# One layer of sparse attention gated by a mixture of experts: two batches' shared expert moved to the last stage, one shift moved from VectorE to DMA, two orders changed

**Trace summary.** How to read it: one execution, slowest core, us unless ns; L and a number is a source line. 1 busy time by engine, 2 the same in 40 slices (tenths; PEclk the granted TensorE clock), 3 DMA queues, 4 the chain that set the end, 5 groups by cost and what they waited for, 6 DMA issues and landing times.

```text
span 537.6 us, 7211 instructions
## 1 busy us (share of the span) xinstructions
PE 451.2 (84%) x2138; PEld 353.4 (66%) x2138; DVE 433.4 (81%) x519; ACT 228.5 (42%) x550; POOL 295.1 (55%) x219
## 2 busy tenths in 40 slices
PE   0699987898988999999999988997997808299495
PEld 0588857785566888888788866886886604154152
DVE  4999479969950999869749998798789999929951
ACT  0245556643324555556555525553553411133121
POOL 2220006560532558887888888878887941530560
PEclk9999998999999999999999998999999977779888
DMA  8856517365446539935995499569937967998952
GB/s 297 278 222 191 168 39 232 102 176 138 142 145 211 158 106 251 247 114 164 256 241 168 142 257 246 152 182 263 242 96 224 259 191 268 260 303 280 322 205 76
DMA packets 45790, 107.72 MB, mean 200 GB/s; under 512 B 7031, under 2 KB 23672, under 8 KB 44731
## 3 DMA queue, kind: packets, MB, share of 16 engines
q1 hardware_dynamic: 39035, 89.71, 57.0%
q0 software_dynamic: 6720, 17.58, 11.8%
HBM read 35.95 MB, written 21.76 MB: 107 GB/s over the span
## 4 chain that ended last, share of the span: by engine, by line
PE 49%; DVE 19%; DMA 8%; POOL 8%; issue 7%; ACT 4%; SPq 4%; POOLq 0%; DVEq 0%; ACTq 0%
PE bank_d L933 16%; PE bank_d L942 11%; PE bank_d L1003 5%; DMA w_e<-shared 4%; DVE sco L845 3%; PE q_ps L942 3%; POOL acc L564 3%; PE bank_d L931 2%; POOL routed L568 2%; POOL xs L534 2%; DVE acc L908 2%; DVE kslot L840 2%; PE bank_d L938 2%; DMA xs<-normalised,reads 2%; SPq L458 2%
## 5 line engine op out<-in xcount | busy, mean ns | idle before, releaser
L564 POOL TENSOR_TENSOR acc<-acc,vslots 128x1024 f32<-128x1024 f32 x48 | 115.9, 2414 | 88.1 <-DVE vslots L901 86.7
L933 PE MATMUL bank_d<-w_e,tile_f 128*128 x560 | 145.5, 383 | 0.1
L933 PEld LDWEIGHTS bank_d<-w_e,tile_f 128*128 128x128 f32 x560 | 97.3, 192 | 8.5 <-issue 0.3
L534 POOL DMA_INDIRECT xs<-normalised,reads x70 | 76.7, 1096 | 38.9 <-ACT tile_f L634 16.7
L568 POOL DMA_INDIRECT routed<-ys,writes x70 | 74.9, 1070 | 20.6 <-issue 18.5
L901 DVE TENSOR_TENSOR vslots<-vslots,prb_ps 128x1024 f32<-128x1024 f32 x48 | 57.7, 1210 | 20.0 <-DMA vslots<-v 20.0
L840 DVE TENSOR_TENSOR kslot<-q_ps,kslot 128x1024 f32<-128x1024 f32 x48 | 58.3, 1215 | 1.5 <-DMA kslot<-rows 1.5
L931 PE MATMUL bank_d<-brow,tile_row 128*128 128x256 f32 x140 | 53.5, 382 | 5.8 <-ACT tile_f L644 4.8
L845 DVE TENSOR_REDUCE sco<-kslot 128x64 f32<-128x1024 f32 x48 | 57.4, 1209 | 0.0
L652 ACT ACTIVATE ys<-bank_d,slot_w 128x256 f32<-128x256 f32 x70 | 33.1, 473 | 35.1 <-PE bank_d L933 35.1
L1048 PE MATMUL bank_d<-w_e,cst 128*128 128x512 f32 x32 | 19.6, 697 | 32.9 <-DMA w_e<-shared 32.9
(11 more groups left out here) (138 smaller groups left out, 923.4 us busy)
## 6 DMA issues: line engine op xcount, KB each, us to landing
kslot<-rows SPq DMA_DIRECT2D x24, 448.0 KB
vslots<-v SPq DMA_DIRECT2D x24, 448.0 KB
rows<-in_x SPq DMA_DIRECT2D x16, 512.0 KB, 9.0
w_e<-routed SPq DMA_DIRECT2D x8, 1024.0 KB, 7.7
normalised<-rows SPq DMA_DIRECT2D x8, 512.0 KB, 3.0
w_e<-shared SPq DMA_DIRECT2D x8, 512.0 KB, 8.6
out_x<-w_e SPq DMA_DIRECT2D x8, 512.0 KB, 4.7
kslot<-rows SPq DMA_DIRECT2D x8, 504.0 KB
```

The costliest lines, as they stand in the source:

```text
L534: pool.indirect_dma_start(xs[:, m % XR, :], None, xn_dram, bass.IndirectOffsetOnAxis(ap=reads[:, m:m + 1], axis=0), bounds_check=NT * P - ...
L564: pool.tensor_tensor(dst, dst, src, ALU.add).then_inc(pv_added, 1)
L933: mm = pe.matmul(o, left(c), right(c), start=False, stop=c == CH - 1)
```

**Starting point.**

| what | before |
|---|---|
| median time; lowest and highest | 541.03 us; 539.05 and 541.43 us |
| the profiled execution's own time; its span | 539.52 us; 537.6 us |
| busy share of the span: PE, DVE, ACT, POOL | 84%, 81%, 42%, 55% |
| chain that ended last: PE, DVE, DMA, POOL, issue | 49%, 19%, 8%, 8%, 7% |
| mean granted TensorE clock | 0.956 |
| score product of distance 64 (L837), one half of 64 x 1024 | 1.22 us |
| value product of distance 64 (L897), one half of 64 x 1024 | 1.22 us |
| score or value product of a shifted distance, 128 x 1024 | 1.2 us |
| hardware DMA queue q1 | 89.71 MB, 57.0% of 16 engines' span |
| load of one batch's shared rows, 512 KB, issue to landing (median) | 8.6 us |

**Task.**

```python
xn = layernorm(x)
# attention, 16 heads of 16; row t sees only t and t - 1, t - 2, t - 4, ..., t - 256:
# 10 distances in all (those that reach before row 0 are left out)
s = softmax(q @ k.T / 4 over the 10 distances) @ v @ W_proj + b_proj
# feed-forward: one shared expert for all rows, and the two best of seven routed ones
shared = gelu(xn @ sw1 + sb1) @ sw2 + sb2
routed = sum of the 2 experts with the largest logits, weighted by their softmax
out = x + s * silu(shared + routed)
```

**Modification.** There are four parts. First, the shared expert of batches 6 and 7 leaves stage 1. Its first product (`shup`) now stands just ahead of that batch's `gsum`, and the second product is added into the same PSUM bank as the routed rows, so for these two batches nothing is written to DRAM or loaded back. The attention result of these batches goes to the places of batches 0 and 1 in `xnt`, since `xnt` of 6 and 7 is still needed. Two tiles move into stage 1, from stages 3 and 4. The buffers of the last stage for shared rows and results become one ring of three. Second, batch 0 is normalised before the statistics of batch 1 and the bias tables. Third, four value products rather than two stand between the two halves of the softmax, where ScalarE computes the exponent. Fourth, distance 64 goes through the DMA rings as distances 1 to 32 do, one copy pair for k and one for v in each batch; its value products are added by GpSimd.

```diff
-DIST = [0, 128, 256, 64, 1, 2, 4, 8, 16, 32]
-HALF = 3
+DIST = [0, 128, 256, 1, 2, 4, 8, 16, 32, 64]
-WHOLE = 4
+WHOLE = 3
-          16: ((0, 112),), 32: ((0, 96),)}
+          16: ((0, 112),), 32: ((0, 96),), 64: ((0, 64),)}
+HS = 3
-TILES_AT = {1: 3, 2: 13, 3: 14, 4: 14, 5: 13, 6: 13}
+TILES_AT = {1: 5, 2: 13, 3: 13, 4: 13, 5: 13, 6: 13}
-SHARED_AT = {1: (2, 3, 4, 5, 6, 7)}
+SHARED_AT = {1: (2, 3, 4, 5)}
+LATE = (6, 7)
...
     for b in range(B + 1):
+        out += [("shup", b, 0), ("shup", b, 1)] if b in LATE else []
         out += [("gsum", b, 0), ("gsum", b, 1)] if b < B else []
...
+BEHIND = 4
...
-        if b == B or 0 < b and i < ND - 2:
+        if b == B or 0 < b and i < ND - BEHIND:
             s += pv(b - 1, i)
     if 0 < b < B:
-        s += [("sm1", b)] + pv(b - 1, ND - 2) + pv(b - 1, ND - 1) + [("sm2", b)]
+        s += [("sm1", b)] + [x for i in range(ND - BEHIND, ND) for x in pv(b - 1, i)] + [("sm2", b)]
...
-        s += [("stat", b)] if b < B else []
-        s += [("tables",)] if b == 1 else []
+        s += [("stat", b)] if b < B and b != 1 else []
         if 0 <= b - 1 < B:
             s += [("norm", b - 1), ("xnput", b - 1), ("txn", b - 1, 0), ("txn", b - 1, 1)]
+        s += [("stat", 1), ("tables",)] if b == 1 else []
...
-            n = b % GS
-            return (w1_f[:, n * 2 * TC:(n + 1) * 2 * TC].rearrange("p (t k c) -> p t k c", t=TT, k=2),
-                    w2_f[:, n * TC:(n + 1) * TC], w2_f[:, (GS + n) * TC:(GS + n + 1) * TC],
+            n, m = b % GS, 2 * GS + b % HS
+            sh = wts_f[:, m * TC:(m + 1) * TC]
+            return (wts_f[:, n * 2 * TC:(n + 1) * 2 * TC].rearrange("p (t k c) -> p t k c", t=TT, k=2), sh, sh,
...
+                    if b >= HS and b not in LATE:
+                        sp.wait_ge(o_out[b % HS], 16 * (b // HS))
                     y, sh, g, xo = comb(b)
                     sp.dma_start(y.rearrange("p t k c -> p (t k c)"), routed_b[b]).then_inc(g_in[b], 16)
-                    sp.dma_start(sh, flat(shared_b[b])).then_inc(g_in[b], 16)
+                    if b not in LATE:
+                        sp.dma_start(sh, flat(shared_b[b])).then_inc(g_in[b], 16)
...
-                    pe.matmul(dst[:], ident, sh[:, j * T:(j + 1) * T], start=False, stop=True).then_inc(fullsem, 1)
+                    if b in LATE:
+                        drained(pe, ("shup", b, 0), ("shup", b, 1))
+                        pair(dst[:], lambda n, c: hs[:, c, (2 * j + n) * P:(2 * j + n + 1) * P],
+                             lambda c: wts[:, 2 * E + 1, c, :], dense_pick[:], brow[:, C:2 * C], False).then_inc(fullsem, 1)
+                    else:
+                        pe.matmul(dst[:], ident, sh[:, j * T:(j + 1) * T], start=False, stop=True).then_inc(fullsem, 1)
```

More of the change, by code:

```diff
@@ L41 @@
 TC = TT * C
-DIST = [0, 128, 256, 64, 1, 2, 4, 8, 16, 32]
-HALF = 3
+DIST = [0, 128, 256, 1, 2, 4, 8, 16, 32, 64]
 ND = len(DIST)
-WHOLE = 4
+WHOLE = 3
 NSH = ND - WHOLE
-COLUMN = [0, 8, 9, 7, 1, 2, 3, 4, 5, 6]
+COLUMN = [0, 8, 9, 1, 2, 3, 4, 5, 6, 7]
 NEAR = 8
 PIECES = {1: ((0, 112), (112, 15)), 2: ((0, 126),), 4: ((0, 112), (112, 12)), 8: ((0, 120),),
-          16: ((0, 112),), 32: ((0, 96),)}
+          16: ((0, 112),), 32: ((0, 96),), 64: ((0, 64),)}
 E = 7
-SHARED = E
 EPS = 1e-5
@@ L303, in build @@
         xnt = sb("xnt", [P, B, CH * T])
-        w1_e, w2_e = sb("w1_e", [P, E + 1, CH, C]), sb("w2_e", [P, E + 1, CH, C])
+        wts = sb("wts", [P, 2 * E + 2, CH, C])
+        w1_e, w2_e = wts[:, 0:E + 1], wts[:, E:2 * E + 1]
         wqkv = sb("wqkv", [P, CH, WIDE])
@@ L315, in build @@
         vslots = sb("vslots", [P, VS, TC])
-        prod = [sb("prod_a", [P, TC]), sb("prod_b", [P, TC])]
-        part = sb("part", [P, TC])
+        prod = [sb("prod_a", [P, TC]), sb("prod_b", [P, (TT - 1) * C])]
+        part = sb("part", [P, (TT - 1) * C])
         acc = [sb(f"acc{i}", [P, TT, C]) for i in range(2)]
@@ L359, in build @@
         bias_tmp = kslot[1][0:BIAS_ROWS, 0:WIDE]
-        w1_f, w2_f = flat(w1_e[:]), flat(w2_e[:])
+        wts_f = flat(wts[:])
         def comb(b):
-            n = b % GS
-            return (w1_f[:, n * 2 * TC:(n + 1) * 2 * TC].rearrange("p (t k c) -> p t k c", t=TT, k=2),
-                    w2_f[:, n * TC:(n + 1) * TC], w2_f[:, (GS + n) * TC:(GS + n + 1) * TC],
+            n, m = b % GS, 2 * GS + b % HS
+            sh = wts_f[:, m * TC:(m + 1) * TC]
+            return (wts_f[:, n * 2 * TC:(n + 1) * 2 * TC].rearrange("p (t k c) -> p t k c", t=TT, k=2), sh, sh,
                     rows_f[:, C + b * TC:C + (b + 1) * TC])
@@ L406, in build @@
         sg_done, o_made = sem("sg_done"), sem("o_made")
-        o_out = [sem(f"o_out{i}") for i in range(GS)]
+        o_out = [sem(f"o_out{i}") for i in range(HS)]
         def full(eng, stage):
@@ L432, in landed, with home @@
             return 16 * sum(len(PIECES[DIST[WHOLE + j % NSH]]) + 1 for j in range(n % size, n + 1, size))
-        def near(b, i):
-            return i < WHOLE
+        def home(b):
+            return b - LATE[0] if b in LATE else b
         block = ctx.enter_context(nc.Block())
@@ L452, in _ @@
             sp.dma_start(ebias[:], expert_bias.rearrange("(a e) -> a e", a=1).to_broadcast([P, E])).then_inc(small_in, 16)
-            for raw, dst in ((w1, w1_e), (w2, w2_e)):
-                sp.dma_start(dst[:, SHARED], raw[E].rearrange("(c p) n -> p c n", p=P)).then_inc(ws_in, 16)
+            for raw, at in ((w1, 2 * E), (w2, 2 * E + 1)):
+                sp.dma_start(wts[:, at], raw[E].rearrange("(c p) n -> p c n", p=P)).then_inc(ws_in, 16)
             def shift(dst, src, d, signal):
@@ L515, in _ @@
                     sp.wait_ge(o_made, b + 1)
-                    sp.dma_start(out_b[b], comb(b)[2].rearrange("p (t c) -> p t c", c=C)).then_inc(o_out[b % GS], 16)
-            for j in range(GS):
-                sp.wait_ge(o_out[j], 16 * B // GS)
+                    sp.dma_start(out_b[b], comb(b)[2].rearrange("p (t c) -> p t c", c=C)).then_inc(o_out[b % HS], 16)
+            for b in range(B - HS, B):
+                sp.wait_ge(o_out[b % HS], 16 * (b // HS + 1))
         @block.gpsimd
@@ L558, in _ @@
                     b, i = a
-                    lo = DIST[i] if i < WHOLE and i != HALF else 0
+                    lo = DIST[i] if i < WHOLE else 0
                     pool.wait_ge(pv_done, b * ND + i + 1)
@@ L629, in _ @@
                     src, free = full(act, stage)
-                    act.activation(xnt[:, b, j * T:(j + 1) * T], src[:], ACT.Copy).then_inc(free, 1)
+                    if b in LATE:
+                        act.wait_ge(sg_done, home(b) + 1)
+                    act.activation(xnt[:, home(b), j * T:(j + 1) * T], src[:], ACT.Copy).then_inc(free, 1)
                 if kind == "tx":
@@ L642, in _ @@
                     if m < 2:
-                        act.wait_ge(sh_out[0], 16 * B)
+                        act.wait_ge(sh_out[0], 16 * (B - len(LATE)))
                     act.activation(hr_t[:, m % 2], src[:, 0:C], ACT.Copy).then_inc(free, 1)
@@ L650, in _ @@
                     elif m < 2:
-                        act.wait_ge(sh_out[1], 16 * B)
+                        act.wait_ge(sh_out[1], 16 * (B - len(LATE)))
                     act.activation(ys[:, m % YR], src[:, 0:C], ACT.Copy, scale=slot_w[:, m:m + 1]).then_inc(free, 1)
@@ L655, in _ @@
                     src, free = full(act, stage)
-                    if b >= GS and j == 0:
-                        act.wait_ge(o_out[b % GS], 16 * (b // GS))
+                    if b in LATE and j == 0:
+                        act.wait_ge(o_out[b % HS], 16 * (b // HS))
                     act.activation(comb(b)[2][:, j * T:(j + 1) * T], src[:], ACT.Silu).then_inc(free, 1)
@@ L773, in over_heads @@
                 return a.rearrange("p (h a) -> p h a", a=1)
-            def halves(a):
-                h = P // 2
-                return (slice(h, P), flat(a[0:h, 1:TT + 1, :])), (slice(0, h), flat(a[h:P, 0:TT, :]))
             def score_product(b, i):
@@ L825, in _ @@
                     if i < WHOLE:
-                        used = b * ND + i - 1 if i >= 2 else (b - 1) * ND + i + 3
+                        used = b * ND + i - 1 if i == 2 else (b - 1) * ND + WHOLE - i
                         if used > 0:
@@ L833, in _ @@
                         src = kslot[n % KS][:]
[L834 to L840, removed]
+                    dve.tensor_tensor(score_product(b, i), q_ps[:, lo:TC], src, ALU.mult).then_inc(smul_done, 1)
                 if kind == "sred":
@@ L888, in _ @@
                             if b * (ND - 1) + i > 1:
-                                dve.wait_ge(pv_added, (b - 1) * (ND - 1) + HALF if i == 1 else b * (ND - 1) + i - 1)
+                                dve.wait_ge(pv_added, (b - 1) * (ND - 1) + i if i == 1 else b * (ND - 1) + i - 1)
                             dst = part[:, 0:TC - DIST[i] // P * C]
@@ L894, in _ @@
                         src = dst = vslots[:, n % VS, :]
```

(16 more changed lines are left out.)

**Predicted.** TensorE was taken to bound stage 1 and the first part of stages 2 to 6, with DVE, TensorE and POOL sharing the limit later. Terms: -11.5 - 4 - 2 - 1.3 + 3 = -16 us, so 525 us, range 513 to 538.

**Outcome.** New time over old: 1.0195, so slower.

The changed kernel takes 549.85 us (median of 4 runs, 548.59 to 553.76), the kernel before 540.04 us in the same comparison (4 runs, 538.44 to 541.43). The ratio is 1.0195 with a 95% interval of 1.0131 to 1.0259: slower by some 2%.

What follows compares the result with a forecast made beforehand.

Steps and rivals of the forecast that it cites:

- The step that failed: Softmax of each batch: two more value products behind the exponent fill up to 2.4 us of DVE's 3.8 us wait.
- The way to slower that the prediction named: Empty v ring, late POOL adds, queued copies: DVE waits 3 us more in seven stages, tail 8 us; about 547 us; slower 0.09.
- the tail: After the last projection: 6 to 8 us more, against two shorter loads and a shorter DVE chain; 3 us net loss.
- two shared experts out of stage 1 and two tiles in: Stage 1, held by TensorE: two experts out remove 16.9 us, tiles in cost 2.7 us each; gain 11.5 us.
- the stages behind it: Stages 2 to 6, with the moved tiles, gain 4 us; stage 7 gains 2 us.
- the front: Start of the kernel: batch 0's normalisation moves into idle time, gaining 1.3 us.
- Distance 64 by DMA: Each batch: takes 3.7 us from DVE, gives POOL a 2.41 us add and engines two copies; little of DVE's gain shows.

**Why the prediction was wrong.**

The prediction was 525 us, with a range of 513 to 538, from 16 us saved; measured were 549.85 us, 2% slower than before.

**The main cause is one copy's issue.** Each value product in the plan carries the issue of the copy of v that is needed three products later, and all these copies are issued by SyncE in the order of the plan. When two more products were put behind the exponent of the softmax, the product that issues the copy for the batch's last distance, 64, moved with them, behind the last reductions of the scores and the k copies that wait for these. VectorE's waits for copies of v rose from 20.0 to 74.4 us, up to 14.6 us at a time. With only that copy issued at its old place, and the four products left where they were, the ratio to the kernel before went from 1.0195 to 0.9951, and the waits for v to 15.2 us. With two products behind the exponent, as before the change, and all else as changed, it was 0.9895. With distance 64 on VectorE and four products behind the exponent, the issue of the last copy (there of distance 32) at its old place took the kernel from 565.7 to 537.6 us.

**The step that failed** was that the two more value products "can fill up to 2.4 us of the 3.8 us that DVE waits there per batch", with nothing set against it for the copy that one of them issues. The 3.8 us are a mean of 30.7 us over eight batches; the waits were four, 4.8, 14.2, 2.0 and 9.7 us in batches 0, 1, 2 and 7, so that in batches 3 to 6 there was nothing to fill. In the changed kernel 8.7 us of them were left, but much of the rest was covered by the new wait for v and not by work: with the copy at its old place 16.1 us were left, against 23.4 us with two products behind the exponent.

**The way to slower that the prediction named** came close, and in part by chance. It was an empty ring of v copies, 3 us more of waiting in each of seven stages and 8 us in the tail, 547 us, and all of slower had a chance of 0.09. (By its own terms, 525 us with 21 us of waits and 5 more of tail, that is 551 us.) The ring of v was where VectorE waited: 9.3 to 14.6 us in stages 1 and 2, where it had been 3.1 us at most, and 8.6 to 11.1 us in stages 4 to 6, where it had been 3.1 us at most. But the prediction put the cause in late GpSimd adds and queued copies. SyncE waited longer for those adds in the faster kernel with the copy at its old place (24.1 us) than in the changed one (11.9 us).

**Up to the end of batch 7's softmax: most of the gain was there, and the copy took it.** The prediction had 18.8 us for all terms up to there: 11.5 for two shared experts out of stage 1 and two tiles in, 4 and 2 for the stages behind it, and 1.3 of the front. With two products behind the exponent 15.4 us came, 9.1 of them by the end of batch 1's softmax and 6.3 behind it. TensorE then began q of batch 2, which the plan has late in stage 1, at 160.97 us rather than 172.29. In the changed kernel 1.8 us were left at the end of batch 7's softmax, 13.6 us less; against the kernel that differs by the copy's place alone (483.9 and 472.3 us) it lost 11.6 us.

**The tail: mis-sized.** The prediction had 3 us net: 6 to 8 us more behind the last projection, less what two shorter loads and a shorter chain of VectorE give back. From the end of batch 7's softmax to the end of the span it took 62.1 us against 51.9, and 62.7 us with two products behind the exponent: 10.2 to 10.8 us more. Behind the last projection 11.5 us passed to the multiplication rather than 5.9, 5.6 us more, which is near the forecast. What failed is the part that was to be given back: ahead of the last projection the tail grew too, by 4.6 to 5.2 us. A term that the prediction left out lies there: results and shared rows now use one ring of three, so that a store has to land before shared rows can be loaded into its slot, and such stores lie on the chain that ended last, where none lay before the change. With two products behind the exponent and all shared experts back in stage 1, where all eight batches load shared rows, SyncE waited 33.2 us for such stores and the last part took 58.5 us, 6.6 us more than before the change, all of it ahead of the last projection. No run undid the ring by itself, so its share is read from the chain alone and not shown. What the two copies more per batch add was not taken apart either; with distance 64 on VectorE and two products behind the exponent the last part took 60.7 us, against 62.7 us.

So without the late copy the kernel would have missed the forecast as well. With two products behind the exponent the span is 533.0 us against 537.6: 15.4 us gained and 10.8 lost again in the tail, 4.6 us where 16 were forecast.

**Distance 64 by DMA: right that little shows.** With two products behind the exponent it made no difference that can be told (0.9895 with it and 0.9931 without, intervals that overlap), though it took 32 us from VectorE's busy time. It was not the traffic that made the change slow: with distance 64 back on VectorE and the copy still late, the kernel took 565.7 us. There VectorE's work and the wait lay end to end, and 3.35 us more work made stage 3 some 3.6 us longer.

**The front: the size was right.** The transposes of batch 1, with which TensorE's unbroken work begins, start at 19.23 rather than 19.92 us, and the first shared expert at 64.15 rather than 65.55 us: 1.4 us, where 1.3 us were forecast. No run undid this part of the change by itself.

**What to carry to other kernels.**

When an instruction moves in a plan that several engines walk, list what else that plan entry triggers: a prefetch bound to a consumer's place moves with the consumer, and a product moved to fill a wait can delay its own input. Prefetch entries are better placed by the slot that they need than by the product that they stand beside. And before a buffer is made to serve both a store and a later load, look whether the queue that issues the load also has to wait for the store.

**What the runs showed of the hardware.**

A shift of 512 KB in two pieces took 15 to 16 us from its issue to its use in stage 3 of two kernels (258.22 to 273.17 us in the changed one, 246.61 to 262.78 us with its copy issued at the old place), with the DMA engines 0.81 busy in that stage of the changed kernel. At the front a store of 512 KB of normalised rows landed in 2.8 us (median). That the difference is time spent behind other copies is an inference and was not measured by itself.

The granted clock fell as well. In the changed kernel the 8 matmuls of a q pair at 308.62 us took 3.41 us, and 1.73 us in most places: that is the lower of the two levels, 1.2 GHz. TensorE had waited 4.32 us for VectorE ahead of this pair, and 19.5 us in 4 waits ahead of such pairs in all, the longest 5.9 us. The mean granted clock from 300 to 420 us was 0.90, against 0.97 before. What the lower clock added to the time was not taken apart from the waits.
